# Graph layer 1: half of the pre-activation added by VectorE, weighted one-hots built on ScalarE

### What is the reference?

```python
edge_feat = jnp.concatenate([x[src], x[tgt]], axis=1)
h = jax.nn.relu(edge_feat @ W1 + b1)
w = jax.nn.sigmoid(h @ W2 + b2)[:, 0]
agg = jax.ops.segment_sum(w[:, None] * x[src], tgt, num_segments=x.shape[0])
attended = x + agg
out = layernorm(attended) * gamma + beta      # then layernorm(x + out)
```

### What does the change do?

In layer 1 the identity matmuls go. VectorE adds PSUM (Q) to the gathered P in the ring, in place, by two operations of 512 columns a group, and takes the logits from the ring. The one-hots are no longer made by VectorE: ScalarE forms the distance of each edge's column to each column of the window, |rel - iota|, while the weights are not yet known, and then relu(weight - weight * distance), which is the weight at distance 0 and zero at every other whole distance. TensorE's pre-activation no longer waits for the gather; VectorE's add and TensorE's sums do.

```diff
@@ -171,6 +171,7 @@
         act_out = sb("act_out", [P, TILES, D])
         logit = sb("logit", [P, SLOTS, TILES])
         weight = sb("weight", [P, SLOTS, TILES])
+        neg_weight = sb("neg_weight", [P, SLOTS, TILES])
         fin = sb("fin", [BN, 2, D])
         q_rows = ST[:, :, :, :].rearrange("p s t c -> p (s t c)")[:, 0:3 * GE]
 
@@ -195,8 +196,8 @@
         q_split, ln0, ln1, tab_out = (sem(n) for n in ("q_split", "ln0", "ln1", "tab_out"))
         cleared = sem("cleared")
         src_in1, gath1, row_in, q_in = sems("src_in1_", 4), sems("gath1_", 4), sems("row_in", 4), sems("q_in", 4)
-        st_ready, h_done, dot_done, sig_done, sw_ready, agg1, acc1 = (
-            sem(n) for n in ("st_ready", "h_done", "dot_done", "sig_done", "sw_ready", "agg1", "acc1"))
+        st_ready, h_done, p_added, dot_done, sig_done, neg_done, apart, sw_ready, agg1, acc1 = (
+            sem(n) for n in ("st_ready", "h_done", "p_added", "dot_done", "sig_done", "neg_done", "apart", "sw_ready", "agg1", "acc1"))
         x1_in, cut1, sum_tr, fin_out, passed = (sem(n) for n in ("x1_in", "cut1", "sum_tr", "fin_out", "passed"))
 
         def gather_x(u):
@@ -825,6 +826,26 @@
                         dve.wait_ge(acc1, g)
                     accumulate(dve, ps_agg[u % 2][:, 0:W], acc_x, at).then_inc(acc1, 1)
 
+                def add_p(i, u):
+
+                    g = SLOTS * i + u
+                    dve.wait_ge(gath1[u], TILES * DMA * (i + 1))
+                    for k in range(2):
+                        rows_p = ring[:, u, :].rearrange("p (j c) -> p j c", c=2 * D)[:, 4 * k:4 * (k + 1), D:2 * D]
+                        dve.wait_ge(h_done, 2 * g + 1 + k)
+                        last = nc.vector.tensor_tensor(rows_p, ps4[2 * (u % 2) + k][:, :].rearrange("p (j c) -> p j c", c=D),
+                                                       rows_p, ALU.add)
+                    last.then_inc(p_added, 1)
+
+                def dots(i, u):
+
+                    g = SLOTS * i + u
+                    dve.wait_ge(p_added, g + 1)
+                    for j in range(TILES):
+                        last = nc.vector.scalar_tensor_tensor(act_out[:, j, :], ring[:, u, (2 * j + 1) * D:(2 * j + 2) * D], 0.0, w2_bc,
+                                                              ALU.max, ALU.mult, accum_out=logit[:, u, j:j + 1])
+                    last.then_inc(dot_done, 1)
+
                 def one_hots(i, u):
                     g = SLOTS * i + u
                     dve.wait_ge(row_in[u], DMA * (i + 1))
@@ -839,28 +860,16 @@
                         one_hots(*ahead(i, u))
                     before, two_before = back(i, u, 1), back(i, u, 2)
                     if there(before[0]):
-                        dve_logits(dve, before[1], SLOTS * before[0] + before[1], 2 * (before[1] % 2))
+                        add_p(*before)
+                        dots(*before)
                     if there(two_before[0]):
                         sums(*two_before)
-                    if there(before[0]):
-                        weigh(*before)
                     if u == 3 and there(i - 1):
                         dve_first1(dve, i - 1)
                     if u == 0 and there(i - 2):
                         dve_second1(dve, i - 2)
                     if u == 1 and there(i - 2):
                         dve_third1(dve, i - 2)
-
-                def weigh(i, u):
-
-                    g = SLOTS * i + u
-                    dve.wait_ge(sig_done, g + 1)
-                    if there(i - 1):
-                        dve.wait_ge(agg1, g - SLOTS + 1)
-                    for j in range(TILES):
-                        last = nc.vector.tensor_scalar(S[:, u, j, :], iota_w[:, :], rel[:, bass.ds(TILES * g + j, 1)],
-                                                       weight[:, u, j:j + 1], ALU.is_equal, ALU.mult)
-                    last.then_inc(sw_ready, 1)
 
                 one_hots(0, 0)
                 dve.wait_ge(cleared, 1)
@@ -872,9 +881,9 @@
                 for u in range(SLOTS):
                     step(TURNS - 1, u)
                 dve_second1(dve, PAIRS - 2)
-                dve_logits(dve, SLOTS - 1, G - 1, 2)
+                add_p(TURNS - 1, SLOTS - 1)
+                dots(TURNS - 1, SLOTS - 1)
                 sums(TURNS - 1, SLOTS - 2)
-                weigh(TURNS - 1, SLOTS - 1)
                 dve_third1(dve, PAIRS - 2)
                 sums(TURNS - 1, SLOTS - 1)
                 for phase in (dve_first1, dve_second1, dve_third1):
@@ -884,22 +893,21 @@
                 def pre_activation(i, u):
 
                     g = SLOTS * i + u
-                    pe.wait_ge(gath1[u], TILES * DMA * (i + 1))
                     pe.wait_ge(q_in[u], DMA * (i + 1))
                     pe.wait_ge(st_ready, g + 1)
                     if there(g - 2):
-                        pe.wait_ge(dot_done, g - 1)
+                        pe.wait_ge(p_added, g - 1)
                     for j in range(TILES):
                         cols = ps4[2 * (u % 2) + j // 4][:, (j % 4) * D:(j % 4 + 1) * D]
-                        nc.tensor.matmul(cols, ident[:, :], ring[:, u, (2 * j + 1) * D:(2 * j + 2) * D], start=True, stop=False)
                         for k in range(3):
                             last = nc.tensor.matmul(cols, ST[:, u, j, :], q_win[:, u, k * D:(k + 1) * D],
-                                                    start=False, stop=k == 2)
+                                                    start=k == 0, stop=k == 2)
                         if j % 4 == 3:
                             last.then_inc(h_done, 1)
 
                 def summed(i, u):
                     g = SLOTS * i + u
+                    pe.wait_ge(gath1[u], TILES * DMA * (i + 1))
                     pe.wait_ge(sw_ready, g + 1)
                     if there(g - 2):
                         pe.wait_ge(acc1, g - 1)
@@ -929,10 +937,34 @@
                 pe_turn1(pe, PAIRS - 1)
 
             def act_layer1(act):
+                def distances(i, u):
+
+                    g = SLOTS * i + u
+                    if there(i - 1):
+                        act.wait_ge(agg1, g - SLOTS + 1)
+                    for j in range(TILES):
+                        last = nc.scalar.activation(S[:, u, j, :], iota_w[:, :], ACT.Abs, scale=-1.0,
+                                                    bias=rel[:, bass.ds(TILES * g + j, 1)])
+                    last.then_inc(apart, 1)
+
+                def weigh(i, u):
+
+                    g = SLOTS * i + u
+                    act_weights(act, u, g)
+                    act.wait_ge(sig_done, g + 1)
+                    nc.scalar.mul(neg_weight[:, u, :], weight[:, u, :], -1.0).then_inc(neg_done, 1)
+                    act.wait_ge(neg_done, g + 1)
+                    act.wait_ge(apart, g + 1)
+                    for j in range(TILES):
+                        last = nc.scalar.activation(S[:, u, j, :], S[:, u, j, :], ACT.Relu, scale=neg_weight[:, u, j:j + 1],
+                                                    bias=weight[:, u, j:j + 1])
+                    last.then_inc(sw_ready, 1)
+
                 def step(i, u):
                     before = back(i, u, 1)
                     if there(before[0]):
-                        act_weights(act, before[1], SLOTS * before[0] + before[1])
+                        weigh(*before)
+                    distances(i, u)
                     if u == 3 and there(i - 1):
                         act.wait_ge(acc1, SLOTS * i + 2)
                         act_cut1(act, i - 1)
@@ -940,12 +972,14 @@
                         act_store1(act, i - 2)
 
                 act.wait_ge(mix, PAIRS)
+                act.wait_ge(rel_done, G)
+                act.wait_ge(agg0, G)
                 for n in range(PEELED * SLOTS):
                     step(*divmod(n, SLOTS))
                 with act.Fori(PEELED, TURNS) as i:
                     for u in range(SLOTS):
                         step(i, u)
-                act_weights(act, SLOTS - 1, G - 1)
+                weigh(TURNS - 1, SLOTS - 1)
                 act_store1(act, PAIRS - 2)
                 act.wait_ge(acc1, G)
                 act_cut1(act, PAIRS - 1)
```

### Where does the old version spend its time?

One profiled execution on the slowest core, in us unless ns is written; L12 is line 12 of the kernel. 1 busy time (PEld: TensorE's weight loads), 2 busy tenths in 40 slices (PEclk: granted clock), 3 DMA queues, 4 the chain that ended last, 5 costly groups with the idle time before them and its releaser, 6 DMA issues.

```text
span 2179.5 us, 38681 instructions
## 1 busy us (share of the span) xinstructions
PE 1546.4 (71%) x10412; PEld 1373.2 (63%) x10412; DVE 1333.6 (61%) x5925; ACT 130.0 (6%) x322; POOL 1592.2 (73%) x1672
## 2 busy tenths in 40 slices
PE   1877777877788678678756777767677677776764
PEld 1766666666667566566546666666666666665764
DVE  2855665656656665666336566676666566666666
ACT  3000000000000000000010000000000000000000
POOL 5777777777777777777377777777777777777772
PEclk9877877778867896886768888888888888888887
DMA  3444443444444444444255555555555555555551
GB/s 97 141 115 109 130 122 111 130 113 111 131 112 118 124 121 117 116 121 113 63 137 144 148 146 145 146 145 147 146 146 147 144 149 145 142 148 146 148 140 51
DMA packets 190065, 279.26 MB, mean 128 GB/s; under 512 B 78083, under 2 KB 123290, under 8 KB 190027
## 3 DMA queue, kind: packets, MB, share of 16 engines
q0 software_dynamic: 66560, 163.68, 28.0%
q1 hardware_dynamic: 103774, 100.66, 16.0%
q10 hardware_dynamic: 19693, 14.48, 2.3%
HBM read 263.98 MB, written 14.69 MB: 128 GB/s over the span
## 4 chain that ended last, share of the span: by engine, by line
POOL 45%; PE 21%; issue 18%; DMA 10%; DVE 2%; POOLq 0%; SPq 0%; ACT 0%; DVEq 0%; ACTq 0%
POOL ring L205 28%; POOL ring L804 18%; PE ps L894 8%; DMA ring<-table,src_slot 7%; PE ps L896 4%; PE ps_agg L692 4%; PE ps_agg L907 3%; DMA ring<-in_x_dram,src_slot 2%; DMA x_blk<-in_x_dram 1%; DVE S L861 0%; PE ps L471 0%; DMA src_slot<-in_src_dram 0%; PE ps L473 0%; PE ps L392 0%; PE ps L393 0%
## 5 line engine op out<-in xcount | busy, mean ns | idle before, releaser
L804 POOL DMA_INDIRECT ring<-table,src_slot x832 | 798.4, 960 | 285.4 <-issue 245.5
L205 POOL DMA_INDIRECT ring<-in_x_dram,src_slot x832 | 792.8, 953 | 266.5 <-issue 250.8
L692 PE MATMUL ps_agg<-S,ring 128*128 128x128 f32 x3328 | 528.3, 329 | 248.2 <-DMA ring<-in_x_dram,src_slot 211.9
L894 PE MATMUL ps<-ring,ident 128*128 128x128 f32 x1664 | 485.0, 383 | 292.9 <-DMA ring<-table,src_slot 274.1
L692 PEld LDWEIGHTS ps_agg<-S,ring 128*128 128x128 f32 x3328 | 496.9, 239 | 286.8 <-DMA ring<-in_x_dram,src_slot 229.2
L894 PEld LDWEIGHTS ps<-ring,ident 128*128 128x128 f32 x1664 | 346.2, 258 | 310.6 <-issue 216.7
L573 DVE SCALAR_TENSOR_TENSOR act_out<-ps,bcast 128x128 f32<-128x128 f32 x832 | 190.1, 286 | 258.7 <-PE ps L896 258.5
L896 PE MATMUL ps<-q_win,ST 128*128 128x128 bf16 x2496 | 347.9, 262 | 0.0
L896 PEld LDWEIGHTS ps<-q_win,ST 128*128 128x128 bf16 x2496 | 269.5, 122 | 28.7
L861 DVE TENSOR_SCALAR S<-iota_w,rel,weight 128x128 f32<-128x128 f32 x832 | 223.0, 362 | 6.4 <-ACT weight L579 5.0
L907 PE MATMUL ps_agg<-S,ring 128*128 128x128 f32 x1664 | 209.4, 280 | 3.5 <-DVE S L861 3.5
(11 more groups left out here) (113 smaller groups left out, 1057.0 us busy)
## 6 DMA issues: line engine op xcount, KB each, us to landing
ring<-in_edge_attr_dram SPq DMA_DIRECT2D x103, 512.0 KB, 3.5
rel_bc<-rel_rows SPq DMA_DIRECT2D x104, 256.0 KB, 3.5
ring<-in_x_dram,src_slot POOLq DMA_INDIRECT x832
ring<-table,src_slot POOLq DMA_INDIRECT x832
q_win<-q_parts SPq DMA_DIRECT2D x104, 96.0 KB, 2.2
table<-tab_blk ACTq DMA_DIRECT2D x26, 242.0 KB
q_parts<-q_blk ACTq DMA_DIRECT2D x26, 181.5 KB
src_slot<-in_src_dram SPq DMA_DIRECT2D x206, 4.0 KB
```

Source lines behind the costliest of these rows:

```text
L205: nc.gpsimd.indirect_dma_start(out=ring[:, u, j * D:(j + 1) * D], out_offset=None, in_=x, in_offset=bass.IndirectOffsetOnAxis(ap=src_slot[ ...
L692: last = nc.tensor.matmul(ps_agg[u % 2][:, at:at + W], ring[:, u, lhs_at + j * D:lhs_at + (j + 1) * D], S[:, u, j, :], start=j == 0, stop= ...
L804: nc.gpsimd.indirect_dma_start(out=ring[:, u, 2 * j * D:2 * (j + 1) * D], out_offset=None, in_=table, in_offset=bass.IndirectOffsetOnAxis( ...
L894: nc.tensor.matmul(cols, ident[:, :], ring[:, u, (2 * j + 1) * D:(2 * j + 2) * D], start=True, stop=False)
```

### How long did it take before?

| what | value |
|---|---|
| median of 3 runs | 2181.16 us (2178.41 to 2184.42) |
| profiled execution, time and span | 2181.37 us, 2179.5 us |
| TensorE matmuls busy | 1546.4 us (71%) |
| VectorE busy | 1333.6 us (61%) |
| ScalarE busy | 130.0 us (6%) |
| GpSimd busy | 1592.2 us (73%) |

### What did the forecast say?

GpSimd's issue of indirect gathers was taken to bound layer 1, so steady state 0 us; the tail adds about 1.7 plus some 0.5 us, less a few us perhaps trimmed from gathers: about 2181 us, range 2172 to 2190.

### Faster or slower?

About level: a run takes 0.3% more time than it did.

The changed kernel took 2188.76 us (median of 6; 2185.50 to 2189.12), the kernel before 2180.85 us beside it (median of 6; 2178.41 to 2184.42). The ratio is 1.003, with an interval of 1.002 to 1.004: slower by 7.9 us.

A forecast was written before the change was run, and what follows sets the result against it.

The forecast's parts named there:

- GpSimd's issue of gathers bounds layer 1: Layer 1, 1160 to 2130 us: 768 gathers busy 736.9 us plus 226.3 us issue gap, 10.1 us a group of eight.
- the wait for ring slots: Layer 1 gathers waiting for TensorE's sums to give back a slot: 7.6 us in 25 cases, no longer than ordinary gaps.
- The change leaves the gathers alone; steady state: 0 us: Layer 1 steady stretch: no engine fills up, slots come back sooner for a queue that did not wait, so 0 us.
- The mean of 960 ns: Layer 1, 1160 to 2130 us: mean issue time of the 768 indirect gathers on GpSimd, taken as unchanged.
- less VectorE traffic might trim a few us: Layer 1 gathers: less VectorE traffic may shorten them by a few us.
- Only the tail moves, about +2.2 us: End of the kernel: adds ahead of the last logits, about +1.7 us, plus some 0.5 us for extra ScalarE steps.
- The start of the second last pair's normalisation: Tail, on VectorE from 2147.04 us: ScalarE's longer work ahead of its cut should start it about as late as before.
- the adds did go in front of the last logits: Tail, on VectorE: the two adds come before the last logits and cost about +1.7 us.
- the extra ScalarE steps: Tail: ScalarE's additional steps add some 0.5 us.
- the ScalarE operations fit in a group: Layer 1 steady stretch: ScalarE's seventeen operations cost under 6.7 us of a 10.1 us group, so it does not fill up.
- The rival that was named, ScalarE filling up to 2200 us: Layer 1: ScalarE operations far longer, or function tables loaded twice a group; group 10.3 us, kernel about 2200; slower had chance 0.12.

### Why was the prediction wrong?

The forecast was no change, at 2181 us, with a chance of 0.12 of slower. The kernel took 2188.76 us against 2180.85, slower by 0.3% (ratio 1.002 to 1.004): inside the stated range, but a real loss. The cause is two things of about equal size, neither of them a full engine. VectorE's making of the one-hots `ST`, which the change does not touch, came to stand across the starts of GpSimd's gather instructions, and the gathers took 3.2 us longer in all (1053.8 us from first to last in place of 1050.6), although the weighted one-hots that had slowed them before were gone from VectorE. And the last group's work behind the last gather, which nothing hides, became 3.3 us longer (39.0 us in place of 35.7). The remaining 1.2 us of the difference between the two traces lie ahead of layer 1, where this start varied by 5.3 us over seven traces.

**GpSimd's issue of gathers bounds layer 1: right.** In the trace after, the 765 gathers between 1160 and 2130 us are 737.8 us busy with 231.2 us of their own gaps, and the wait for ring slots is down to 1.8 us. The gaps between all the gathers came to 253.1 us before and after, so the 228 us of work taken from TensorE bought them nothing.

**"The change leaves the gathers alone; steady state: 0 us": the step that failed.** The instruction that issues a gather has no fixed length. An undisturbed one took 0.95 us; one that started some 0.15 us after VectorE began an `ST` (0.48 us long) took 1.13 to 1.15 us. VectorE's work in a group follows the landing of that group's gathers, so a change of what VectorE does can fix another alignment. After the change, 45 of 104 `ST` operations began 1.0 to 1.2 us behind a gather's start and ran into the next one (11 before), and lengthened it by 191 ns on average, 8.6 us in all. With most of each `ST` left out the sum of what the gathers took above 945 ns each fell from 15.4 to 5.2 us; with two of four `ST` only made at another moment it fell to 8.3 us, and the kernel went from 1.003 of the time before to 0.9994. The mean of 960 ns that the prediction read from the row held such a loss already, 12.2 us above 945 ns. Of these, 7.9 us lay on gathers that overlapped the weighted one-hots the change took from VectorE, so the remark that less VectorE traffic might trim a few us named something real: with the one-hots moved to ScalarE alone the gathers took 7.7 us less. But the sum counted on it to offset the end, and with the add as well `ST` and the logits lost more than it gained. The amount of traffic is not what counts: VectorE lost work and the gathers got longer.

**The parts do not add up.** With the add of P alone the gathers took 1045.6 us and the kernel 0.9955 of the time before; with ScalarE's one-hots alone 1042.9 us and 0.999; with both 1053.8 us and 1.003. Each half alone shortens the gathers, by 5.0 and 7.7 us, and both together lengthen them. With the add alone the weighted one-hots stayed on VectorE, and yet only 1.1 us above 945 ns a gather lay on the gathers that overlapped them, against 7.9 before: they had come to stand elsewhere.

**"Only the tail moves, about +2.2 us": the mechanism was right, two terms were mis-sized.** The start of the second last pair's normalisation did stay, at 3.3 us behind the last gather's start against 3.1, and the adds did go in front of the last logits, at +1.3 us where 1.7 was given. But the extra ScalarE steps were put at 0.5 us and took 1.3: the last one-hots were done 3.8 us after their weights began, against 2.5 on VectorE. A relu one-hot takes some 0.40 us (eight in 3.18 us), VectorE's 0.27 (eight in 2.14 us). The last sum, whose 16 matmul records are the same work, took 3.75 us in place of 3.01, a term the prediction did not have. With the last group alone worked on as before, the end came back to 35.0 us and the kernel to 1.0012.

**That the ScalarE operations fit in a group: right.** The seventeen were bounded by 6.7 us; eight relus, eight distances and the negation took 3.18 + 2.43 + 0.21 = 5.8 us in a group of 10.1, and with the weights' 0.30 us 6.1.

**The rival that was named, ScalarE filling up to 2200 us, did not come.** ScalarE loaded function tables twice in the whole execution, as before. The rival that did come, a shift of alignment between VectorE and GpSimd, was not on the list.

What the runs leave open: that `ST` slows the gathers, and that VectorE's weighted one-hots did, is shown by runs that shortened, moved or removed them. The 4.2 us of the change on gathers that overlap logits and not `ST` are read from overlaps alone; no run took the logits away or moved them by themselves.

### What carries over to other kernels?

Where GpSimd's issue of indirect transfers bounds a stage, look at the spread of its durations and not at their mean: what lies above the shortest is paid in full, and here most of it went with VectorE operations that stand across the starts. Then the moment of such an operation is worth as much as its length, and moving it by a few instructions (7.0 us here) can be worth more than taking 200 us from an engine that has slack. At the end of a kernel price every step of the last group by its latency on the engine that it moves to: ScalarE was free there, and still slower.

### What did the runs show of the hardware?

A gather instruction on GpSimd is sensitive to one VectorE operation at certain moments only. With `ST`, a tensor_scalar over 1024 bfloat16 columns, begun 0.15 us ahead of a gather the gather took 1.13 to 1.15 us; begun 0.8 to 0.9 us into a gather it cost nothing (1 ns or less on average in 22 cases of the change); begun 0.4 to 0.5 us into one it cost 114 ns in 10 cases of the kernel before. The adds, PSUM and SBUF to SBUF, cost nothing: 0.7 ns on average over the 206 gathers that they overlapped in the kernel with the add alone. VectorE can also be the one that waits. With ScalarE's one-hots alone, 15 `ST` that began 0.48 to 0.66 us into a gather took 0.54 to 0.72 us; all ended 1.19 us behind that gather's start, and the gathers kept their 0.95 us:

```profile
1845.67 0.95 POOL L805 DMA_INDIRECT ring<-table,src_slot  x1 [0.30 <-issue]
...
1846.15 0.72 DVE L834 TENSOR_SCALAR ST<-rel_bc,iota_p 128x1024 bf16<-128x1024 bf16 x1
```

In the kernel before, with other VectorE work close ahead of `ST`, it was the gather that grew at such moments in seven cases, by 141 to 243 ns, and `ST` in two.

The Trainium skill, page "SBUF — State Buffer", section "Who interferes with whom", says that a tensor_scalar of VectorE may enter a mode that holds a port pair shared with GpSimd, that whichever of the two comes first has it for its whole instruction, and that the other blocks. The trace agrees that either can delay the other, and not on the whole instruction: the gather begun 0.15 us behind the start of `ST` grew by 0.18 to 0.20 us where 0.33 us of `ST` were left, and an `ST` begun 0.8 to 0.9 us into a gather still took 0.48 to 0.49 us. There the measurement decides.

TensorE's clock was lower where it had less to do, and its matmuls were slower. From 1160 to 2130 us the granted clock averaged 0.84 before and 0.83 with ScalarE's one-hots alone, which keeps the identity matmuls; it averaged 0.71 in the change and with the add alone, which do without them. The sums' matmuls took 279 ns on average before and 370 in the change. While the gathers bound the stage this cost nothing. In the end it did: over the last sum the granted clock was 0.64 before (between the two levels of 1.2 and 2.4 GHz), after 3.5 us without a matmul, and 0.50 in the change (the lower level throughout), after 7.8 us without one. First before, then after:

```profile
2157.50:2160.60 3.10, 3.01 (x16) 2.72 (x16) 2.48 (x15) 0.00 (x0) 0.00 (x0) 0.64 0.00 0
```

```profile
2164.70:2168.60 3.90, 3.75 (x16) 3.49 (x16) 0.00 (x0) 0.00 (x0) 0.00 (x0) 0.50 0.12 32
```

Both lines are from the view of stretches: stretch, length, then busy time of TensorE, its weight loads, VectorE, ScalarE and GpSimd, the granted clock, the share of the DMA engines and GB/s.
